# The first two chunks of a cross-attention block written out by hand, with the second chunk's scores and maxima placed among the first chunk's exponentials

**Trace summary.** One profiled execution on the slowest core, in us unless ns is written; L12 is line 12 of the kernel. 1 busy time (PEld: TensorE's weight loads), 2 busy tenths in 40 slices (PEclk: granted clock), 3 DMA queues, 4 the chain that ended last, 5 costly groups with the idle time before them and its releaser, 6 DMA issues.

```text
span 367.1 us, 6189 instructions
## 1 busy us (share of the span) xinstructions
PE 349.7 (95%) x2270; PEld 272.2 (74%) x2270; DVE 240.5 (66%) x415; ACT 172.9 (47%) x224; POOL 79.6 (22%) x71
## 2 busy tenths in 40 slices
PE   7979979899999999999999999999999999979996
PEld 7755456388758895788768886789768875769896
DVE  4893585578856894588665894788657863383441
ACT  2576416554556355643565536645554454521320
POOL 7489200810060003500150005300150020002000
PEclk9999999999999999999999999999999999999999
DMA  7871331156105730364124720462225501420101
GB/s 251 291 208 52 86 88 60 50 102 152 59 33 124 157 96 27 107 117 119 58 87 99 167 60 30 115 133 81 73 94 115 135 3 50 106 29 2 57 2 57
DMA packets 25749, 34.25 MB, mean 93 GB/s; under 512 B 6091, under 2 KB 15103, under 8 KB 25471
## 3 DMA queue, kind: packets, MB, share of 16 engines
q1 hardware_dynamic: 24432, 31.95, 33.6%
q10 hardware_dynamic: 1039, 1.37, 1.1%
q0 software_dynamic: 256, 0.63, 0.6%
HBM read 7.93 MB, written 4.19 MB: 33 GB/s over the span
## 4 chain that ended last, share of the span: by engine, by line
PE 84%; DVE 8%; DMA 4%; ACT 2%; issue 1%; SPq 0%; DVEq 0%; ACTq 0%
PE ps L976 25%; PE ps L915 23%; PE ps L929 9%; PE ps L944 6%; PE ps L831 5%; PE ps L1006 5%; PE ps L805 5%; PE ps L845 4%; DMA x<-in_x 3%; DVE neg_max L606 2%; PE ps L854 1%; DVE xt_lo L696 1%; DVE h_lo L661 1%; ACT probs L510 1%; DVE xt_lo L593 1%
## 5 line engine op out<-in xcount | busy, mean ns | idle before, releaser
L510 ACT ACTIVATE probs<-ps 77x1024 f32<-77x1024 f32 x64 | 61.8, 1016 | 60.1 <-PE ps L1006 59.9
L976 PE MATMUL ps<-w_hi,h_hi 128*128 128x256 f32 x256 | 75.9, 296 | 2.5 <-DVE h_lo L661 2.2
L976 PE MATMUL ps<-w_hi,h_lo 128*128 128x256 f32 x256 | 72.2, 282 | 0.0
L976 PE MATMUL ps<-w_lo,h_hi 128*128 128x256 f32 x256 | 72.1, 282 | 0.0
L530 ACT ACTIVATE h_full<-ps,par 128x512 f32<-128x512 f32 x64 | 43.5, 688 | 48.8 <-PE ps L915 48.7
L976 PEld LDWEIGHTS ps<-w_hi,h_hi 128*128 128x128 f32 x256 | 48.3, 189 | 20.9 <-issue 15.9
L606 DVE TENSOR_REDUCE neg_max<-ps 128x8 fp32r<-128x616 f32 x64 | 48.0, 794 | 10.0 <-PE ps L845 9.9
L976 PEld LDWEIGHTS ps<-w_lo,h_hi 128*128 128x128 f32 x256 | 48.3, 189 | 0.1
L976 PEld LDWEIGHTS ps<-w_hi,h_lo 128*128 128x128 f32 x256 | 48.3, 189 | 0.0
L915 PE MATMUL ps<-x2t_hi,w_hi 128*128 128x512 f32 x128 | 40.9, 400 | 0.7 <-ACT h_full L530 0.7
L355 POOL TENSOR_TENSOR var_eps<-mv,eps 128x4 f32<-128x4 f32 x8 | 1.8, 221 | 183.2 <-DVE mv L582 183.2
(11 more groups left out here) (96 smaller groups left out, 517.6 us busy)
## 6 DMA issues: line engine op xcount, KB each, us to landing
q_stack<-qt_hi SPq DMA_DIRECT2D x64, 128.0 KB, 2.8
x<-in_x SPq DMA_DIRECT2D x8, 512.0 KB, 3.4
q_stack<-qt_lo SPq DMA_DIRECT2D x32, 128.0 KB, 2.6
out<-x SPq DMA_DIRECT2D x7, 512.0 KB, 2.9
h_full<-o_raw SPq DMA_DIRECT2D x14, 128.0 KB, 2.6
h_lo<-o_raw SPq DMA_DIRECT2D x14, 128.0 KB, 2.6
h_full<-max_inv SPq DMA_DIRECT2D x7, 256.0 KB, 4.3
h_lo<-max_inv SPq DMA_DIRECT2D x7, 256.0 KB, 4.7
```

The costliest lines, as they stand in the source:

```text
L510: act.activation(probs[0:NK, g % PTR, :, :], PAIR[g % 2][0:NK], ACT.Exp, scale=SCALE).then_inc(S["exp_ready"], 1)
L976: last = pe.matmul(BANK[CD[s]][:, q * D:(q + 1) * D], h[a][:, f, (2 * s + q) * P:(2 * s + q + 1) * P], w2[w][:, f, :], start=(f == 0 and q ...
```

**Timings so far.**

- median of 3 runs: 370.48 us (369.83 to 370.5)
- the profiled execution: time, span: 368.89 us, 367.1 us
- TensorE matmul busy: 349.7 us, 95% of the span
- VectorE, ScalarE, GpSimd busy: 240.5, 172.9, 79.6 us
- the chain that ended last, by engine: PE 84%, DVE 8%, DMA 4%, ACT 2%
- TensorE busy in 0 to 80 us: 69.3 us
- TensorE busy in 120 to 280 us: 159.6 us
- granted clock of TensorE, whole span: 0.998

**Computes.**

```python
q = layernorm(x, ln_q_g, ln_q_b) @ Wq.T
k, v = split(layernorm(ctx, ln_kv_g, ln_kv_b) @ Wkv.T)
attn = softmax(q @ k.T * 16 ** -0.5)        # per head, rows of x by 77 keys
x = x + (attn @ v) @ Wo.T + bo
x = x + silu(x @ W1.T + b1) @ W2.T + b2     # 256 -> 1024 -> 256
```

**Change tried.** The phases of the first and the second chunk leave the common loop code and are written out. In the first chunk's opening, the query bias is computed sooner, VectorE makes the low part of Wq before that of x, GpSimd spreads the keys and normalises the second chunk, and the stacking DMAs are divided between two queues. The first two pairs of either chunk (`first_pairs`) no longer wait for a row of maxima sent by DMA: a second matmul subtracts the maxima into the same bank. The second chunk's scores go to two single banks (`scores_by_bank`), between the first chunk's pairs and values. Its maxima, its first four pairs and their stacking stand ahead of the division of the first chunk's outputs. ScalarE copies two of the first chunk's outputs, VectorE makes the second chunk's high queries, and the splitting of W1 and W2 comes behind the first chunk's exponentials. The rest, from the second feed-forward product of the first chunk on, keeps its order.

```diff
+            stack_keys(sp, 1, 0, "k_first_loaded")
+            sp.wait_ge(S["q_zeroed"], 1)
+            for r, s, ready in ((0, 0, "q_hi_ready"), (1, 1, "q_lo_ready")):
+                sp.wait_ge(S[ready], upto(FIRST, KT, KT))
+                for g in range(QPT):
+                    stack_queries(sp, r, s, g)
+            sp.wait_ge(S["mt_ready"], upto(FIRST, 1, 1))
+            for g in range(SENT, NP):
+                send_max(FIRST, g)
+            sp.wait_ge(S["q_hi_ready"], upto(SECOND, KT, KT))
+            sp.wait_ge(S["q_lo_ready"], upto(SECOND, KT, KT))
+            for g in range(QPT):
+                sp.wait_ge(S["st_ps"], upto(FIRST, NP, QPT + g + 1))
+                for r, s in ((0, 0), (2, 0), (1, 1)):
+                    stack_queries(sp, r, s, g)
+            sp.wait_ge(S["mt_ready"], upto(SECOND, 1, 1))
+            for g in range(SENT, NP):
+                send_max(SECOND, g)
+            sp.wait_ge(S["x2_ready"], upto(FIRST, 2, 2))
+            sp.dma_start(xs[0][:], x_d[2]).then_inc(x_loaded[0], 16)
+            sp.wait_ge(S["w2_lo_ready"], 1)
+            gather_o(SECOND, 0)
+            gather_o(SECOND, 1)
+            part2(SECOND, THIRD, FIRST, True)
...
+            pool.wait_ge(S["mask_ready"], 1)
+            for t in range(KT):
+                pool.wait_ge(S["kd_hi_ready"], t + 1)
+                spread_keys(0, (t,))
             norm(SECOND)
-            pool.wait_ge(S["mask_ready"], 1)
+            pool.wait_ge(S["rstd_ready"], upto(SECOND, 1, 1))
+            pool.wait_ge(S["xt_ps"], upto(FIRST, KT, KT))
+            for q in range(QT):
+                pool.tensor_scalar(xn[:, q, :], xs[1][:, q, :], mv[:, q, 0:1], rstd[:, q:q + 1],
+                                   ALU.subtract, ALU.mult).then_inc(S["xn_ready"], 1)
...
+            add_bo(SECOND)
+            lo(w2[1][:], w2_raw, f32(w2[0][:]), "w2_hi_ready", "w2_lo_ready")
             lo(w1[1][:], w1_raw, f32(w1[0][:]), "w1_hi_ready", "w1_lo_ready")
-            lo(w2[1][:], w2_raw, f32(w2[0][:]), "w2_hi_ready", "w2_lo_ready")
-            add_bo(SECOND)
...
+            queries_hi(FIRST, AB_BANKS)
+            act.wait_ge(S["q_zeroed"], 1)
+            act.wait_ge(S["q_hi_ready"], upto(FIRST, KT, KT))
+            for g in range(QPT):
+                stack_queries(act, 2, 0, g)
...
+            for g in range(NP):
+                exps(FIRST, g)
+            act.wait_ge(S["o_raw_ready"], upto(FIRST, QT, 2))
+            for j in (2, 3):
+                act.wait_ge(S["pv_ps"], upto(FIRST, QT, j + 1))
+                act.activation(o_raw[:, j, :], BANK[AB[j % 2]], ACT.Copy).then_inc(S["o_raw_ready"], 1)
+            for w, raw, name in ((w2, w2_raw, "w2"), (w1, w1_raw, "w1")):
                 act.wait_ge(S[name + "_loaded"], 16)
                 act.activation(w[0][:], raw, ACT.Copy).then_inc(S[name + "_hi_ready"], 1)
-
-            for b in range(B):
-                act.wait_ge(S["vd_ps"], b + 1)
-                act.activation(v_all[:, b, :], BANK[AB[b % 2]][0:NK, 0:D], ACT.Copy).then_inc(S["v_ready"], 1)
-            act.wait_ge(S["v_set"], 1)
-            act.wait_ge(S["v_ready"], B)
-            place_values(0)
+            for g in range(NP):
+                exps(SECOND, g)
+                if g == 2:
+                    for k in range(KT):
+                        act.wait_ge(S["at_ps"], k + 1)
+                        act.activation(xt[0][:, k, :], BANK[AB[k]], ACT.Copy).then_inc(S["o_hi_ready"], 1)
+                if g == 4:
+                    turned_x2(FIRST, CD_BANKS)
...
+            dve.wait_ge(S["qb_ps"], 1)
+            dve.tensor_copy(q_bias[:], PROJ[1][:, 0:KT]).then_inc(S["qb_ready"], 1)
             for k in range(KT):
                 dve.wait_ge(S["wq_hi_ready"], k + 1)
                 dve.scalar_tensor_tensor(out=wq[1][:, k, :], in0=wq_raw[:, k, :], scalar=par[:, GQ + k:GQ + k + 1],
                                          in1=f32(wq[0][:, k, :]), op0=ALU.mult, op1=ALU.subtract
                                          ).then_inc(S["wq_lo_ready"], 1)
-
-            dve.wait_ge(S["mask_ready"], 1)
+            for k in range(KT):
+                turned_lo(FIRST, TURNED, k)
+            stats_of(SECOND)
+            mean_var(SECOND)
             for t in range(KT):
                 dve.wait_ge(S["kd_hi_ready"], t + 1)
                 dve.tensor_tensor(k_split[1][:, t, :], BANK[CD[t]][:, 0:B * NK], f32(k_split[0][:, t, :]),
                                   ALU.subtract).then_inc(S["kd_lo_ready"], 1)
-                kd = f32(k_split[0][:, t, 0:NK])
-                dve.tensor_tensor(k_diag[:, t, :, :], kd.unsqueeze(1).broadcast_to([P, HPT, NK]),
-                                  head_mask[:].unsqueeze(2).broadcast_to([P, HPT, NK]), ALU.mult
-                                  ).then_inc(S["k_diag_ready"], 1)
-            dve.wait_ge(S["qb_ps"], 1)
-            dve.tensor_copy(q_bias[:], BANK["A"][:, 0:KT]).then_inc(S["qb_ready"], 1)
-            normalise(SECOND)
+            find_max(FIRST, 0)
             for t in range(KT):
-                queries_lo(FIRST, PROJ, t)
-            for q in range(QT):
+                queries_lo(FIRST, AB_BANKS, t)
+            for q in range(1, QT):
                 find_max(FIRST, q)
             turned_max(FIRST)
...
+            def queries_hi_lo(c, banks, t):
+                dve.wait_ge(S["q_ps"], upto(c, KT, t + 1))
+                dve.tensor_scalar(qt[0][:, t, :], banks[t], q_bias[:, t:t + 1], None, ALU.add
+                                  ).then_inc(S["q_hi_ready"], 1)
+                queries_lo(c, banks, t)
+            def find_max_by_bank(c, q, t):
+                n = KT * q + t
+                heads = neg_max[:, q, :].rearrange("p (a h) -> p a h", a=2)
+                for a, (ready, done, count) in enumerate(((S["s_half_ps"], S["max_half_ready"], n + 1),
+                                                          (S["s_ps"], S["max_ready"], upto(c, QT * KT, n + 1)))):
+                    dve.wait_ge(ready, count)
+                    dve.tensor_reduce(heads[:, a, QPT * t:QPT * t + QPT],
+                                      CD_BANKS[a][:, 0:HPT // 2 * NK].rearrange("p (h k) -> p h k", k=NK),
+                                      AX.X, ALU.max, negate=True).then_inc(done, 1)
+            def divide_o(q):
+                dve.wait_ge(S["ot_ps"], q + 1)
+                o_v = OT[q].rearrange("p (h d e) -> p h d e", h=H, e=2)
+                dve.reciprocal(rsum[:, q, :], o_v[:, :, 0, 1]).then_inc(S["rsum_ready"], 1)
+                dve.wait_ge(S["rsum_ready"], q + 1)
+                dve.tensor_tensor(o_nat[:, q, :].rearrange("p (h d) -> p h d", h=H), o_v[:, :, :, 0],
+                                  rsum[:, q, :].unsqueeze(2).broadcast_to([P, H, HD]), ALU.mult
+                                  ).then_inc(S["o_nat_ready"], 1)
+            for k in range(KT):
+                turned_lo(SECOND, CD_BANKS, k)
+            for t in range(KT):
+                queries_hi_lo(SECOND, CD_BANKS, t)
+            save_o(FIRST, 0)
+            find_max_by_bank(SECOND, 0, 0)
+            find_max_by_bank(SECOND, 0, 1)
+            save_o(FIRST, 1)
+            find_max_by_bank(SECOND, 1, 0)
+            find_max_by_bank(SECOND, 1, 1)
+            find_max_by_bank(SECOND, 2, 0)
+            find_max_by_bank(SECOND, 2, 1)
+            find_max_by_bank(SECOND, 3, 0)
+            find_max_by_bank(SECOND, 3, 1)
+            turned_max(SECOND)
+            for q in range(QT):
+                divide_o(q)
+            o_lo(FIRST, 0)
+            o_lo(FIRST, 1)
+            add_o(FIRST, CD_BANKS)
+            save_o(SECOND, 0)
+            x2_lo(FIRST, CD_BANKS)
+            save_o(SECOND, 1)
+            stats_of(THIRD)
+            dve.wait_ge(S["xn_ready"], upto(SECOND, QT, QT))
+            mean_var(THIRD)
+            save_o(SECOND, 2)
+            invert_sums(SECOND, 0)
+            dve.wait_ge(S["at_ps"], KT)
+            normalise(THIRD)
+            save_o(SECOND, 3)
+            for k in range(KT):
+                turned_lo(THIRD, TURNED, k)
...
+            def scores_by_bank(c, q, t):
+                n = KT * q + t
+                if n == 0:
+                    pe.wait_ge(S["q_lo_ready"], upto(c, KT, KT))
+                else:
+                    pe.wait_ge(S["max_half_ready"], n)
+                half_scores(CD_BANKS[0], q, t, 0).then_inc(S["s_half_ps"], 1)
+                if n > 0:
+                    pe.wait_ge(S["max_ready"], upto(c, QT * KT, n))
+                half_scores(CD_BANKS[1], q, t, 1).then_inc(S["s_ps"], 1)
...
+            def first_pairs(core):
+                pe.wait_ge(S["q_stack_loaded"], upto(core, Q_DMAS * 16, Q_DMAS * 16))
+                if core[1] == 0:
+                    pe.wait_ge(S["k_stack_ready"], core[0] + 1)
+                pe.wait_ge(S["mt_ready"], upto(core, 1, 1))
+                for g in range(SENT):
+                    for e in range(2):
```

(181 more changed lines are left out.)

332 lines of the change are left out of this document (125 added, 207 removed).

**Forecast.** A chain through VectorE and TensorE was taken to bound the kernel up to 86.86 us, with TensorE full after that. Terms of -2, -3 and -2.5 us summed to -7.5 us, giving 363.0 us, range 359.0 to 367.0.

**Effect.** Change in run time: +2.2%.

The changed kernel took 377.74 us (376.23 to 378.99) against 370.15 us for the kernel before, a ratio of 1.0215 with a 95% interval of 1.0155 to 1.0274: slower by 7.6 us, where 363.0 us had been forecast. The profiled execution of the changed kernel took 378.75 us, with a span of 377.0 us against 367.1.

The account below looks back on a forecast made before the run.

Parts of the forecast that it names:

- The step on the opening: Up to the first exponentials: about 3 us sooner, less about 1 us for GpSimd's fuller queue, so -2 us.
- The step between the pairs and the last output: First chunk's first pair to its last output: the forecast gave this stretch no term of its own.
- The step on the division: First chunk's last output to its output projection: 11.51 us falls to an estimated 8.5 us, so -3 us.
- The step behind the projection: Output projection to second feed-forward product, 32.4 us: four pairs and ten unread transposes leave, fewer waits, -2.5 us.
- The rival that was named: Opening: GpSimd's late keys and W1/W2 splitting delay the first feed-forward tile some 10 us; 372 us, slower at chance 0.07.

**Why the prediction was wrong.**

**The main cause: TensorE's clock.** The forecast has no term for the clock: it priced the matmuls of the new opening as the kernel before had run them, at a granted clock of 0.998. The new order made TensorE wait where it had not, 2.83 us before the first chunk's first pair above all, and the clock then fell to half (0.50, 1.2 GHz) from 32 to 38 us, and twice more, around 50 and 60 us. With unread transposes (transposes whose results nobody reads) put into these waits, and no dependence taken away, the clock stayed at 1.00 and the time went from 377.74 to 371.79 us: 5.95 of the 7.6 us that the change had cost. The first wait alone, filled, gave 3.5 us back (374.22 us), with the first pair at the same time as before the filling, so that it was the clock and not a shorter wait. The Trainium skill, "TensorE: Matmul & The Clock Gate", Part 1, "What's actually happening", says that the gate passes either half or all of the array's pulses, by how busy TensorE has been; the rows agree, with 0.50 and 1.00 as the levels.

The rest is the order itself, and the medians understate it, since most executions of the kernel before ran below the clock of its profiled one (22 of 25 at 0.990 to 0.995 over the span). Where the clock over the span was 0.998 or more, the kernel with all waits filled took 371.55 to 371.84 us and the kernel before 368.27 to 369.14: some 3 us slower at full clock. The steps below are the places where these 3 us, and the 7.5 us that had been hoped for, went.

**The step on the opening (2 us sooner) failed.** It removed the DMA of the row of maxima, 1.54 us, from the way to the first pair, and expected the exponentials some 2 us sooner. The first exponential came at 32.26 us against 31.10, and still at 32.20 with all waits filled. The row of maxima had not been the only late arrival: in the kernel before, the profile puts the wait before the first pair down to the stacked low queries (1.2 us, at the weight load) as well as to the row (0.8 us, at the matmul). SyncE's queue of sixteen stacking DMAs ended at 28.27 us there. The change gave it four of keys from GpSimd and took four of high queries away, sixteen again; they end at 28.56 us, and the last lands at 30.68 us. The maxima did end 1 us sooner (26.57 against 27.57 us), but the first pair started at 30.72 us against 30.53, and the matmuls that subtract the maxima were added between it and the first exponential. TensorE, with its own work done at 27.9 us, waited for the low queries.

**The step between the pairs and the last output was not in the sum at all.** With all waits filled, and so at full clock, the first pair to the end of the first chunk's last values took 14.5 us (30.78 to 45.31) against 12.4 (30.53 to 42.96), although the unread transposes in that stretch fell from 2.21 to 0.44 us. The second chunk's scores (3.1 us by the chain of waits), and the matmuls that subtract the maxima (1.07 us for two pairs), stand in TensorE's order between the first chunk's pairs and values. Work moved beneath the exponentials was counted as free.

**The step on the division (3 us off its 11.5 us) had the wrong sign.** At full clock the stretch from the last values to the output projection took 12.5 us, 1 us more. The division ended at 53.4 us, but the transposes of its results stood behind the second chunk's third and fourth pair and began at 55.1 us. With those two pairs put behind the transposes the projection started 1.49 us sooner and the second feed-forward product 1.52 us sooner. The change's own idea, these pairs ahead of the division, thus delayed the first chunk, which is the one on the path.

**The step behind the projection (2.5 us) was mis-sized.** Four pairs did leave that stretch, and the ten unread transposes, but at full clock it took 31.8 us against 32.5: 0.7 us. TensorE was busy 1.3 us less there (28.95 against 30.24 us), and waited 0.6 us more, where fewer waits had been expected: 1.43 us for the last maxima before the second feed-forward product and 0.53 us for the first feed-forward outputs, behind ScalarE's change of tables (1.28 us), neither of which the kernel before has on TensorE; a wait for the turned x of the third chunk shrank from 1.41 to 0.17 us.

**The rival that was named did not decide it.** It gave a slower end to late keys and to the splitting of W1 and W2. The keys did come later, at 30.07 us against 25.50, but 0.6 us before the low queries landed, so they were not the last. The splitting ended 11.7 us before the first feed-forward tile started (59.85 against 71.56 us). The side that the forecast held unlikely, slower, came by a mechanism that was not among its ways.

**The account of the profiled executions.** The span grew by 9.9 us. The second feed-forward product started 8.28 us later: 5.66 us came back with the clock held, 1.52 us of the remaining 2.62 with the two pairs moved, and 1.1 us were not traced further. The other 1.6 us are a fall of the clock at 338.9 us, behind a wait of 2.17 us that both kernels have. Of the eight profiled executions, of both kernels and of the six variants run, four had this late fall, and from the second product to the end they took 281.6 to 281.8 us; the other four took 280.1 to 280.7. Why it occurs in one execution and not in another was not settled. The changed kernel's own times go with their clock, 376.23 and 376.72 us at 0.981 and 0.982, 378.75 and 378.99 at 0.972; whether the late fall is the whole of that difference is not shown, as only one of the four was profiled.

Dropping unread transposes is not the cause by itself: taken out of the kernel before, behind its first pair, they cost 0.65 us (370.82 against 370.17 us, ratio 1.0003 to 1.0044).

**What to carry to other kernels.**

Before a new order is priced at full clock, look for the new waits of TensorE in it; a wait can cost its length and then the matmuls behind it, which here took 5.2 us for a query projection of 3.2. When a DMA is taken off the path, look for what lands next to last, and add up the queue of the engine that issues it: sixteen issues, one after another, took 12.9 us here. A filled wait is a cheap experiment, since it holds the clock and takes no dependence away.

**What the runs showed of the hardware.**

VectorE's cast of 128 by 1024 took 2.14 us beside a GpSimd addition and 0.68 us with the addition held back. The Trainium skill, "SBUF — State Buffer", section "SBUF: two separate sides", says that the two engines share a pair of ports by an exclusive lock; the run agrees: the cast, begun 0.81 us after a GpSimd instruction of 2.40 us, was 1.46 us longer and ended 0.55 us behind it. The time did not follow (371.54 against 371.79 us), as VectorE was not the last arrival once the cast was short.

The same wait of about 2.2 us near the end left the clock at 1.00 in the profiled execution of the kernel before and at half in that of the changed kernel, so one profile does not tell whether a wait costs the clock. A wait of 2.06 us in the kernel before without its later unread transposes left it at 1.00, and one of 1.57 us in the changed kernel with two pieces of its opening given back was followed by 0.50.
